# The hyperbolic projection: mixing, update and moments of the next batch ahead of the present batch's evaluation

**Profiler page.** The page is one execution under the profiler, slowest core; times in us unless marked ns, Lnnn a source line. Parts: engine busy times, 40 slices in busy tenths (PEclk is TensorE's granted clock), DMA queues, the critical chain, the costliest instruction groups (busy, mean ns, idle before and its releaser), DMA issues. The chain is left out here.

```text
span 7434.0 us, 106240 instructions
## 1 busy us (share of the span) xinstructions
PE 4836.5 (65%) x22087; PEld 3505.2 (47%) x22088; DVE 4468.5 (60%) x16092; ACT 2411.3 (32%) x5002; POOL 3683.1 (50%) x3771
## 2 busy tenths in 40 slices
PE   6576777777775588766566666666666225699950
PEld 5354555555553355445434334333343124699940
DVE  5576776776767667645566666666666644333333
ACT  4333333333332144323333333233232334232310
POOL 0777777777773100011177777777777026100036
PEclk8555555555555799878777777777777655899975
DMA  4222222222223421134344444444434553222236
GB/s 131 65 58 59 59 58 59 58 59 59 58 59 86 123 73 69 62 113 148 106 108 107 108 108 107 108 107 108 108 107 108 155 177 130 68 69 68 68 120 193
DMA packets 509954, 704.93 MB, mean 95 GB/s; under 512 B 118788, under 2 KB 388549, under 8 KB 509541
## 3 DMA queue, kind: packets, MB, share of 16 engines
q0 software_dynamic: 152560, 385.59, 20.1%
q1 hardware_dynamic: 345309, 307.17, 13.3%
q10 hardware_dynamic: 11776, 9.46, 0.4%
HBM read 547.90 MB, written 153.98 MB: 94 GB/s over the span
## 5 line engine op out<-in xcount | busy, mean ns | idle before, releaser
L687 POOL DMA_INDIRECT ea_rows<-a_table,ea_src_now x1664 | 1588.7, 955 | 650.5 <-issue 495.5
L687 POOL DMA_INDIRECT eb_rows<-b_table,eb_src_now x1664 | 1586.2, 953 | 565.5 <-issue 470.7
L934 PE MATMUL bank<-ea_msg,ea_hot 128*128 128x136 f32 x3328 | 1135.9, 497 | 86.0 <-DVE ea_msg L811 83.9
L934 PE MATMUL bank<-eb_rows,eb_hot 128*128 128x257 f32 x3328 | 1066.9, 457 | 83.5 <-DVE eb_hot L815 82.2
L934 PEld LDWEIGHTS bank<-ea_msg,ea_hot 128*128 128x128 f32 x3328 | 881.2, 330 | 207.0 <-issue 104.2
L833 DVE TENSOR_TENSOR b_sums<-b_sums,bank 128x257 f32 x1664 | 704.2, 423 | 246.1 <-PE bank L934 177.0
L833 DVE TENSOR_TENSOR a_sums<-a_sums,bank 128x136 f32 x1664 | 491.0, 295 | 390.8 <-PE bank L934 340.3
L934 PEld LDWEIGHTS bank<-eb_rows,eb_hot 128*128 128x128 f32 x3328 | 583.9, 213 | 270.2 <-issue 111.1
L2236 POOL DMA_INDIRECT co_y<-y_rows,co_place x196 | 191.8, 978 | 871.0 <-DVE co_place L2244 810.5
L815 DVE TENSOR_SCALAR eb_hot<-ramp_row,eb_place,eb_weight 128x128 f32<-128x128 f32 x1664 | 578.3, 370 | 22.7 <-ACT eb_weight L857 22.7
L1542 POOL TENSOR_TENSOR x_hp<-x_hp,hp_b_out 128x1792 f32<-128x1792 f32 x14 | 55.4, 3955 | 1042.8 <-DMA x_hp<-x 1042.8
(11 more groups left out here) (492 smaller groups left out, 8254.3 us busy)
## 6 DMA issues: line engine op xcount, KB each, us to landing
ea_rows<-a_table,ea_src_now POOLq DMA_INDIRECT x1664
eb_rows<-b_table,eb_src_now POOLq DMA_INDIRECT x1664
ex_xs<-routed SPq DMA_DIRECT2D x204, 128.0 KB, 2.0
y_rows<-ex_y SPq DMA_DIRECT2D x204, 128.0 KB, 1.7
swt<-st_swt SPq DMA_DIRECT2D x14, 1792.0 KB, 6.5
hp_swt<-swt SPq DMA_DIRECT2D x14, 1792.0 KB, 11.8
b_table<-hp_rows SPq DMA_DIRECT2D x14, 903.0 KB, 6.2
hf_h<-b_table SPq DMA_DIRECT2D x14, 903.0 KB
```

What stands on the lines that cost most here:

```text
L687: nc.gpsimd.indirect_dma_start(rows[:, p, s, :], None, table, bass.IndirectOffsetOnAxis(ap=src_now[:, p, s:s + 1], axis=0)).then_inc(gathe ...
L934: nc.tensor.matmul(ring[k % Q][:, 0:width], hot[:, k // Q % 2, k % Q, :], rhs, start=True, stop=True).then_inc(summed, 1)
```

**Timings so far.**

| what | value |
|---|---|
| median of the timed runs | 7445.99 us |
| the profiled execution | 7435.86 us |
| its span | 7434.0 us |
| PE busy in the span | 4836.5 us (65%) |
| DVE busy | 4468.5 us (60%) |
| ACT busy | 2411.3 us (32%) |
| POOL busy | 3683.1 us (50%) |
| start of the first GpSimd bias of the stage | 3211.46 us |
| start of the last one | 3625.09 us |
| start of the next stage's first gather | 3687.92 us |
| granted TensorE clock, mean | 0.698 of full |

**Reference program.**

```python
x = x + out_x @ W_out + b_out          # end of _L0_ffn_ref: slice weights times w_comb
xn = _layernorm(x, axis=-1)
h_raw = xn @ W.T + b
h_dir = h_raw / jnp.maximum(jnp.linalg.norm(h_raw, axis=-1, keepdims=True), 1e-12)
h_mag = jax.nn.sigmoid(xn @ mag_w.T + mag_b) * 1.5
h = h_dir * h_mag
a_s, a_t = (attn_w[0, :F_out], attn_w[0, F_out:])
scores = h_src @ a_s + h_tgt @ a_t
```

**Patch.**

`Front.scalar` gives its root away to a new `Front.roots`. VectorE takes the scales of batch b, then the update and moments of batch b+1, and then evaluates batch b; ScalarE takes the root of b+1 at the end of its work on b. TensorE mixes batches 0 and 1 first, and in the loop projects b and then mixes b+2. The programs of SyncE and GpSimd are not changed.

```diff
--- before.py
+++ after.py
@@ -172,11 +172,16 @@
         dve.wait_ge(self.rstd_made, b + 1)
         nc.vector.scalar_tensor_tensor(self.shift[:, p, :], self.mv[:, p, :, 0], -1.0, self.rstd[:, p, :], ALU.mult, ALU.mult).then_inc(self.shift_made, 1)
 
-    def scalar(self, act, nc, c, b, p, used, also=None, more=0, free=None):
-
+    def roots(self, act, nc, c, b, p):
 
         act.wait_ge(self.mv_made, b + 1)
         nc.scalar.activation(self.sd[:, p, :], self.mv[:, p, :, 1], ACT.Sqrt, bias=c.eps[:, 0:1]).then_inc(self.sd_made, 1)
+
+    def scalar(self, act, nc, c, b, p, used, also=None, more=0, free=None, rooted=False):
+
+
+        if not rooted:
+            self.roots(act, nc, c, b, p)
         act.wait_ge(self.shift_made, b + 1)
         act.wait_ge(used, 1 + b * T)
         if free:
@@ -1552,18 +1557,19 @@
                 dve.wait_ge(w_turned, 1)
                 op = v.tensor_copy(w_ext[:, :, 0:D], c.bank[4][:, :].rearrange("p (c n) -> p c n", c=2))
                 op.then_inc(w_ready, 1)
-                with batches(dve) as pair:
-                    for p in range(2):
-                        b = pair * 2 + p
-
-                        def update():
-                            dve.wait_ge(x_biased, b + 1)
-                            for i in range(T):
-                                dve.wait_ge(mixed, b * T + i + 1)
-                                v.tensor_tensor(f.x[:, p, i, :], f.x[:, p, i, :], c.bank[4 + i % 4][:, 0:D], ALU.add).then_inc(x_mixed, 1)
-                            dve.wait_ge(x_mixed, 1 + (b + 1) * T)
-
-                        f.vector(dve, nc, b, pair, p, update)
+                def update(b, p):
+
+                    dve.wait_ge(x_biased, b + 1)
+                    for i in range(T):
+                        dve.wait_ge(mixed, b * T + i + 1)
+                        v.tensor_tensor(f.x[:, p, i, :], f.x[:, p, i, :], c.bank[4 + i % 4][:, 0:D], ALU.add).then_inc(x_mixed, 1)
+                    dve.wait_ge(x_mixed, 1 + (b + 1) * T)
+
+                def work(b, pair, p, more):
+
+                        f.scales(dve, nc, b, p)
+                        if more:
+                            f.moments(dve, nc, b + 1, pair + p, 1 - p, lambda: update(b + 1, 1 - p))
 
                         def chain(op, n):
 
@@ -1602,20 +1608,35 @@
                         v.tensor_tensor(c.dst_score[:, bass.ds(b * T, T)], dots[:, 1, :], factor[:, :], ALU.mult).then_inc(scored, 1)
                         dve.wait_ge(scored, b + 1)
 
+                f.moments(dve, nc, 0, 0, 0, lambda: update(0, 0))
+                with dve.Fori(0, NB // 2 - 1) as pair:
+                    for p in range(2):
+                        work(pair * 2 + p, pair, p, True)
+                for p in range(2):
+                    work(NB - 2 + p, NB // 2 - 1, p, p == 0)
+
             @block.scalar
             def _(act):
                 prime(act, f.xt_made)
-                with batches(act) as pair:
-                    for p in range(2):
-                        b = pair * 2 + p
-                        f.scalar(act, nc, c, b, p, projected)
-                        for i in range(T):
-                            act.wait_ge(raw_made, 1 + b * T + i + 1)
-                            nc.scalar.activation(act_junk[:, :], raw[:, i, :], ACT.Square, accum_out=square[:, i:i + 1]).then_inc(squared, 1)
-                            act.wait_ge(squared, b * T + i + 1)
-                        act.wait_ge(bias_added, b + 1)
-                        nc.scalar.activation(ez[:, :], z[:, :], ACT.Exp, scale=-1.0).then_inc(ez_made, 1)
-                        nc.scalar.activation(norm[:, :], square[:, :], ACT.Sqrt).then_inc(norm_made, 1)
+                def work(b, p, more):
+
+                    f.scalar(act, nc, c, b, p, projected, rooted=True)
+                    for i in range(T):
+                        act.wait_ge(raw_made, 1 + b * T + i + 1)
+                        nc.scalar.activation(act_junk[:, :], raw[:, i, :], ACT.Square, accum_out=square[:, i:i + 1]).then_inc(squared, 1)
+                        act.wait_ge(squared, b * T + i + 1)
+                    act.wait_ge(bias_added, b + 1)
+                    nc.scalar.activation(ez[:, :], z[:, :], ACT.Exp, scale=-1.0).then_inc(ez_made, 1)
+                    nc.scalar.activation(norm[:, :], square[:, :], ACT.Sqrt).then_inc(norm_made, 1)
+                    if more:
+                        f.roots(act, nc, c, b + 1, 1 - p)
+
+                f.roots(act, nc, c, 0, 0)
+                with act.Fori(0, NB // 2 - 1) as pair:
+                    for p in range(2):
+                        work(pair * 2 + p, p, True)
+                for p in range(2):
+                    work(NB - 2 + p, p, p == 0)
 
             @block.tensor
             def _(pe):
@@ -1650,12 +1671,12 @@
                             op.then_inc(projected, 1)
 
                 mix(0, 0, 0)
+                mix(1, 0, 1)
                 with pe.Fori(0, NB // 2 - 1) as pair:
                     for p in range(2):
                         project(pair * 2 + p, p)
-                        mix(pair * 2 + p + 1, pair + p, 1 - p)
+                        mix(pair * 2 + p + 2, pair + 1, p)
                 project(NB - 2, 0)
-                mix(NB - 1, NB // 2 - 1, 1)
                 project(NB - 1, 1)
```

**Estimate beforehand.** The prediction took a fully serial loop behind the late load of the mixing weights as the bound: 45 us a batch, +147 us over twelve batches, +12 us at the first evaluation, -11 us at the last batch; 7594 us, range 7550 to 7635.

**After the run.**

| what | before | after |
|---|---|---|
| median of the timed runs | 7446.11 us | 7596.25 us (7591.46 to 7597.54) |
| ratio | 1 | 1.02, 95% interval 1.0182 to 1.0218 |
| the profiled execution, its span | 7435.86, 7434.0 us | 7596.86, 7595.0 us |
| first GpSimd bias of the stage to the next stage's first gather | 476.46 us | 636.95 us |
| mean granted TensorE clock | 0.698 | 0.693 |

The kernel is slower by 150.1 us. In the two traces the stage of the change alone is longer by 636.95 - 476.46 = 160.5 us; the stages around it, which the diff does not touch, differ by +8.6 us ahead of it and -8.1 us behind it. (Single executions of one kernel lie some microseconds apart: the profiled pair differs by 161 us, the medians by 150 us.)

What follows compares the result with a forecast made beforehand.

Steps and rivals of the forecast that it cites:

- The direction and the mechanism: Whole kernel: slower, chance 0.95, since TensorE stands until the load of b+2, issued only once b is scored, has landed.
- The sum: Whole kernel: +147 us over twelve batches, +12 us first evaluation, -11 us last batch; +148 us, so 7594 us.
- The time of a batch: Hyperbolic projection loop: 45 us a batch, 12.2 us more than before, over batches 1 to 12.
- The serial sum of 43.95 us: One batch: 1.8 + 11.8 us to the landed load, 12.4 us mixing, 3.6 us update and moments, 14.35 us evaluation.
- the allowance: One batch: 1 us for TensorE starting after a long idle and the store of x issued right behind the load.
- the last update and moments: One batch, behind the mixing: 3.6 us from the start of the last update to the root on ScalarE.
- The evaluation: End of a batch: 14.35 us, from a first row started at 3470.20 to scores ended at 3484.55.
- The 1.8 us from scores to load: SyncE: the load of the mixing weights is issued 1.8 us after the scores of batch b are written.
- The first evaluation: Start of the stage: the first evaluation comes one mixing later, +12 us.
- The last batch: End of the stage: the last batch needs no mixing, -11 us.
- The strongest way to the other side: Loads early enough: mixing and moments hide behind evaluation, about 26 us a batch, kernel about 7357 us; chance of faster 0.03.

**Why the prediction was right, and which terms were off.**

The main cause: the change makes TensorE mix batch b+2 before it projects batch b+1, while the load of b+2 is still issued only behind the scores of batch b. TensorE waited for the mixing weights twelve times in the stage, 270.5 us in all, and every other engine behind it. With only SyncE's program changed, so that both halves of that load are issued ahead of the scores once their buffers are free, the same reordered kernel took 7369.6 us instead of 7596.3 us. With the wait alone put into the kernel before, it took 7679.1 us instead of 7440.3 us.

- **The direction and the mechanism held.** The prediction said that a load which had a batch of slack would come to stand on the path twelve times, and that the loop would become serial. The trace after shows the load of b+2 asked for 1.7 us after the scores and TensorE idle until it lands.
- **The sum held: 7594 us forecast, 7596.25 us measured, 150.1 us more than before.** That it came so near is in part luck, since terms missed both ways, as the next points tell. In the traces the stage grew by 160.5 us, against 148 us forecast.
- **The time of a batch was put too low: 45 us forecast, 46.42 us measured, 17 us over twelve batches.** The serial sum of 43.95 us was given 1 us for a TensorE that starts after an idle stretch and for the store of x behind the load. In the batch looked at the load landed 14.47 us after the scores, not 13.6, and the first tile was mixed 3.82 us after the start, where a tile in steady flow takes 1.73 us: at a granted clock of 0.50, the lower level of 1.2 GHz, after an idle stretch of 23.1 us. These two alone are 3 us in that batch, 47.07 us long; the allowance should have been 2.5 to 3 us. Of the other terms, the last update and moments took 3.5 us (3.6 forecast). The Trainium skill, "TensorE: Matmul & The Clock Gate", section "Part 1: The HAM clock gate", has the idle array throttled by default and activity releasing it; the trace agrees, 0.50 in the wait and the first tile, 0.97 behind it.
- **The evaluation came out right from a wrong reading: 14.35 us forecast, 14.49 us measured.** The prediction took 14.35 us from the row that it called the first of the batch, at 3470.20; that is the second. From the first row, at 3468.05, the evaluation took 16.50 us in that batch, with a wait of 1.65 us ahead of the second row, and 15.8 us in the mean of all batches before the change. In the kernel after, the first rows are projected before VectorE gets to them, and the evaluation is 14.49 us from its first row. The prediction did not say that the new order would take this wait away; with 15.8 us its sum would have been 1.5 us a batch higher. The 1.8 us from scores to load is likewise taken from the start of the last score instruction; from its end it was 1.7 us.
- **The first evaluation was put too late: 12 us forecast, 6.2 us measured.** From the first bias of the stage to the first scores it took 3255.9 - 3211.46 = 44.4 us before and 3270.7 - 3220.07 = 50.6 us after. The second mixing and its update put the last update before the evaluation back by 12.8 us, as forecast. But they run over what the first batch had to wait for before: from the last update to the first projected row (root, scales, normalisation, transposes, projection) it took 8.4 us before and 3.5 us after, and the evaluation itself 16.3 us before and 14.6 us after, as its rows no longer arrive late. 12.8 - 4.9 - 1.7 = 6.2 us.
- **The last batch held:** without mixing it took 20.5 us from scores to scores where 30.5 us were taken before (577.5 us from first to last scores less twelve times 46.42; 423.5 less twelve times 32.75), 10 us less against 11 forecast.
- **The strongest way to the other side was real but did not apply.** The prediction priced a reordering whose loads are early at about 26 us a batch and 7357 us. These two do not fit each other: twelve batches of 26 us in place of 32.75 us, with +12 and -11 us at the ends, give 7366 us. With early loads it took 28.3 us a batch and 7369.6 us. Two things lengthened a batch: the last three tiles are mixed partly at the lower clock after a wait for a bank (7.46 us in the mean of twelve batches, where 6.08 us were taken before), and a small VectorE operation, now under GpSimd's bias, is held for 1.55 us.

**What to carry to other kernels.**

When an engine is made to work one batch further ahead, find every load that feeds it and count again how long before its use each one is issued: a double buffer whose refill waits for the end of the old consumer has slack for an engine that works one batch ahead, not for one that works two ahead. The refill has to move to the point where its buffer is really free (here after the mixing for the weights, after the normalisation for x). And if a reordering costs more than it can take away, try it once with the suspected wait removed before the order is given up: here the same order was 2.0% slower with the load in its old place and 0.9% faster with it early.

**What the runs showed of the hardware that was not expected.**

A small VectorE operation can be held to the end of a GpSimd operation that runs beside it. In the kernel before, VectorE's timeline of one batch and GpSimd's bias:

```profile
3494.19 0.58 DVE L165 BATCH_NORM_AGGREGATE mv_hp<-stats_hp 128x2 f32<-128x6 f32 x7 [0.15 <-DVE stats_hp L160]
3495.13 0.20 DVE L171 RECIPROCAL rstd_hp<-sd_hp 128x7 f32<-128x7 f32 x1 [0.37 <-ACT sd_hp L179]
3495.37 1.87 DVE L173 SCALAR_TENSOR_TENSOR shift_hp<-mv_hp,rstd_hp 128x7 f32<-128x7 f32 x1
```

```profile
3493.27 3.96 POOL L1542 TENSOR_TENSOR x_hp<-x_hp,hp_b_out 128x1792 f32<-128x1792 f32 x1 [29.27 <-DMA x_hp<-x]
```

The shift of L173 ends at 3497.24, GpSimd's bias at 3497.23. The same line takes 0.17 us in the stages without GpSimd work, and took 1.48 us in the mean of this stage before the change. After the change it is back at 0.17 us, since the bias now falls into the wait for the load: 18.4 us of VectorE time gone from the stage (20.7 to 2.3 us). In the changed kernel with early loads the bias falls on the evaluation instead, and L1616 (`norm` with its lower bound), which reads one tile, is held: 20.9 us in fourteen. The moments and the reciprocal, running under the same bias, were not held. The Trainium skill, "SBUF — State Buffer", section "Who interferes with whom", says that VectorE and GpSimd share one pair of ports, taken as an exclusive lock, by VectorE operations with two SBUF inputs and by those that can enter a two-port mode, `tensor_scalar` among them. The trace agrees on both held lines, and on the moments, which have one input.

TensorE's granted clock fell behind a wait for a bank in the middle of mixing. In the changed kernel with early loads it was 0.98 in the 3.9 us of the wait, 0.53 in the 3.4 us behind it and 1.00 after them, and three tiles took 7.02 us, where 5.45 us is the time at a clock of 1.00. The kernel before shows the same in some batches and not in others. Two of its batches with almost the same wait:

```profile
3418.78 7.13 PE L1636 MATMUL bank<-w_comb,hp_swt 128*128 128x256 f32 x24 [2.90 <-DVE x_hp L1563]
```

```profile
3485.71 5.45 PE L1636 MATMUL bank<-w_comb,hp_swt 128*128 128x256 f32 x24 [2.90 <-DVE x_hp L1563]
```

In the first the granted clock was 0.67 in the 3.4 us behind the wait, in the second 1.00 over the whole of the three tiles. In thirteen batches the three tiles took 5.45 us eight times and 6.94 to 7.13 us five times. So such a wait is priced by the mean over many batches, and not by one batch.
